# B and C of a state-space stage from one accumulation group of 128 output rows

## What was changed

B and C come from one accumulation group whose weights are their 128 columns, so that B lies in PSUM rows 0 to 63 and C in rows 64 to 127 of one bank. One tanh covers both and is written to `sq`, the tile into which the squares of y are written (only their sums are used). VectorE forms B and C from the two halves of it, both into rows 0 to 63 of their tiles. The tiles for B and C are declared with 128 rows, and rows 64 to 127 are cleared once before the stage; the products for G take all 128 rows. Since `sq` is shared, the joint tanh waits for the first square of the step, and the second square for B and C.

```diff
-        Bs = [ar.take(GT * P, D_STATE) for _ in range(2)]
-        Cs = [ar.take(GT * P, D_STATE) for _ in range(2)]
+        Bs = [ar.take(GT * P) for _ in range(2)]
+        Cs = [ar.take(GT * P) for _ in range(2)]
...
+        BC_th = sq
...
-                        act.activation(Bs[par], ps[0:D_STATE, b, 0:384], ACT.Tanh, scale=inv_in[0:D_STATE, 0:1])
-                        act.activation(Cs[par], ps[0:D_STATE, b + 1, 0:384], ACT.Tanh, scale=inv_in[0:D_STATE, 0:1]).then_inc(th_done, 1)
+                        at_least(act, sq_done, 3 * prv.n + 1)
+                        act.activation(BC_th, ps[:, b, 0:384], ACT.Tanh, scale=inv_in[:, 0:1]).then_inc(th_done, 1)
...
                     at_least(act, sq_done, 3 * prv.n + k)
+                    if k == 1 and valid(group):
+                        at_least(act, silu_done, 4 * (group.n + 1))
                     act.activation(sq, y[:, k, :], ACT.Square, accum_out=ssq[:, k:k + 1]).then_inc(sq_done, 1)
...
+            for half in (*Bs, *Cs):
+                dve.memset(half[D_STATE:P], 0.0)
             dve.memset(xE[DK1:E_ROWS], X_SCALE)
...
-                        dve.scalar_tensor_tensor(Bs[par], Bs[par], 1.0, ps[0:D_STATE, b, 0:384], ALU.add, ALU.mult)
-                        dve.scalar_tensor_tensor(Cs[par], Cs[par], 1.0, ps[0:D_STATE, b + 1, 0:384], ALU.add, ALU.mult).then_inc(silu_done, 1)
+                        for dst, at in ((Bs[par], 0), (Cs[par], D_STATE)):
+                            last = dve.scalar_tensor_tensor(dst[0:D_STATE], BC_th[at:at + D_STATE], 1.0, ps[at:at + D_STATE, b, 0:384], ALU.add, ALU.mult)
+                        last.then_inc(silu_done, 1)
...
-                            for i in range(2):
-                                c0 = PROJ + i * D_STATE
-                                last = nc.tensor.matmul(ps[0:D_STATE, b + i, 0:384], W[0:n, c0:c0 + D_STATE], T[0:n].rearrange("p k t -> p (k t)"),
-                                                        start=m == 0, stop=m == 4)
+                            last = nc.tensor.matmul(ps[:, b, 0:384], W[0:n, PROJ:IN_W], T[0:n].rearrange("p k t -> p (k t)"),
+                                                    start=m == 0, stop=m == 4)
```

## The computation

```python
zxbcdt = x_t @ W_in
z   = zxbcdt[:, :D_INNER]
xBC = silu(zxbcdt[:, D_INNER:D_INNER + CONV_CH] * w_last + conv_b)
Bm  = xBC[:, D_INNER:D_INNER + D_STATE]        # D_STATE = 64
Cm  = xBC[:, D_INNER + D_STATE:]
h = h * dA[:, :, None, None] + (dt[:, :, None] * x)[..., None] * Bm[:, None, None, :]
y = jnp.einsum('bhpn,bn->bhp', h, Cm) + D[None, :, None] * x
...
y = y * rsqrt(mean(y * y) + EPS) * norm_w      # the squares of y
```

## The kernel as it stood

| | before |
|---|---|
| median of 3 runs | 1672.37 us (1669.88 to 1677.16) |
| profiled execution, its time / its span | 1673.89 us / 1672.1 us |
| TensorE matmul busy | 1381.5 us (83%), 14831 instructions |
| VectorE busy | 1058.7 us (63%), 2841 instructions |
| ScalarE busy | 845.3 us (51%), 1480 instructions |
| GpSimd busy | 705.1 us (42%), 993 instructions |
| mean granted TensorE clock | 0.927 of full speed |

### Profiler output for the unedited kernel

How to read it: one execution, slowest core, us unless ns; L and a number is a source line. 1 busy time by engine, 2 the same in 40 slices (tenths; PEclk the granted TensorE clock), 3 DMA queues, 4 the chain that set the end, 5 groups by cost and what they waited for, 6 DMA issues and landing times.

```text
span 1672.1 us, 46102 instructions
## 1 busy us (share of the span) xinstructions
PE 1381.5 (83%) x14831; PEld 1213.9 (73%) x14832; DVE 1058.7 (63%) x2841; ACT 845.3 (51%) x1480; POOL 705.1 (42%) x993
## 2 busy tenths in 40 slices
PE   4792477889888888888871599999999999999996
PEld 3792256667666666666651289999999999999996
DVE  3564368888888888888875844455545444455543
ACT  1210346666666666666751245544444555554553
POOL 1000144566666666666542523333333333333331
PEclk9896688999999999999975589999999999999998
DMA  9984032321111111111130011111111111111110
GB/s 220 300 213 127 9 95 81 98 77 58 57 57 57 57 57 57 57 57 57 57 96 28 5 37 45 41 39 41 41 42 40 41 40 42 42 40 41 42 43 12
DMA packets 76563, 110.39 MB, mean 66 GB/s; under 512 B 8784, under 2 KB 62493, under 8 KB 76374
## 3 DMA queue, kind: packets, MB, share of 16 engines
q1 hardware_dynamic: 61256, 72.92, 14.8%
q0 software_dynamic: 12304, 34.28, 6.9%
q10 hardware_dynamic: 2944, 2.42, 0.7%
HBM read 80.56 MB, written 36.16 MB: 70 GB/s over the span
## 4 chain that ended last, share of the span: by engine, by line
PE 58%; DVE 12%; ACT 9%; issue 8%; POOL 1%; DMA 0%; DVEq 0%; ACTq 0%; POOLq 0%
PE ps L1564 20%; PE ps L1423 7%; PE ps L1584 6%; PE ps L1586 6%; PE ps L1585 6%; PE ps L1445 5%; PE ps L1573 2%; DVE arena L1091 2%; DVE arena L486 2%; PE ps L1427 1%; DVE arena L1076 1%; ACT arena L804 1%; DVE arena L1075 1%; PE ps L1504 1%; ACT arena L824 1%
## 5 line engine op out<-in xcount | busy, mean ns | idle before, releaser
L1564 PE MATMUL ps<-arena,w_all 128*128 128x128 f16 (+1 forms) x5820 | 348.7, 220 | 3.3 <-ACT arena L904 2.7
L904 ACT ACTIVATE arena<-ps,inv_h 128x768 f32<-128x768 f32 x194 | 172.8, 891 | 346.9 <-PE ps L1564 346.9
L1564 PEld LDWEIGHTS ps<-arena,w_all 128*128 128x128 f16 (+3 forms) x5820 | 337.1, 98 | 7.9 <-issue 5.6
L1584 PE MATMUL ps<-w_all,arena 128*128 128x192 f16 (+1 forms) x1164 | 287.2, 247 | 3.0 <-DVE arena L1347 2.9
L1586 PE MATMUL ps<-w_all,arena 128*128 128x192 f16 (+1 forms) x1164 | 287.3, 247 | 0.0
L1585 PE MATMUL ps<-w_all,arena 128*128 128x192 f16 (+1 forms) x1164 | 287.2, 247 | 0.0
L729 POOL DMA_INDIRECT out_dram<-arena x97 | 102.5, 1057 | 375.7 <-DVE arena L1342 361.3
L1340 DVE SCALAR_TENSOR_TENSOR arena<-ps,arena 128x192 f32<-128x192 f32 x97 | 40.5, 418 | 249.4 <-PE ps L1587 249.4
L1347 DVE SCALAR_TENSOR_TENSOR arena<-arena,g_scale 128x768 f16<-128x768 f32 x194 | 191.6, 1028 | 2.0 <-ACT arena L907 2.0
L907 ACT ACTIVATE arena<-arena,g_scale 128x768 f16<-128x768 f32 x194 | 181.4, 935 | 7.9
L1445 PEld LDWEIGHTS ps<-arena 128*128 128x128 f32 x1080 | 131.5, 195 | 42.9 <-DVE arena L486 23.3
(11 more groups left out here) (264 smaller groups left out, 2988.1 us busy)
## 6 DMA issues: line engine op xcount, KB each, us to landing
ffn_rows<-arena SPq DMA_DIRECT2D x30, 577.5 KB, 3.4
arena<-h_rows SPq DMA_DIRECT2D x60, 288.0 KB, 3.2
arena<-in_L_ffn_W_dram SPq DMA_DIRECT2D x18, 576.0 KB, 6.1
w_all<-in_x_dram SPq DMA_DIRECT2D x16, 588.0 KB
arena<-in_L_ffn_W_dram SPq DMA_DIRECT2D x18, 384.0 KB, 3.6
arena<-in_L_ffn_W_dram SPq DMA_DIRECT2D x36, 192.0 KB, 4.3
h_rows<-in_txt_dram POOLq DMA_DIRECT2D x1, 6144.0 KB, 34.2
h_rows<-w_all SPq DMA_DIRECT2D x16, 147.0 KB
```

The costliest lines, as they stand in the source:

```text
L904: act.activation(g32[i].rearrange("p (b f) -> p b f", b=2), ps[:, bank:bank + 2, 0:384], ACT.Gelu, scale=inv_h[:, 0:1]).then_inc(gelu_done ...
L1564: last = nc.tensor.matmul(o, lhs, r, start=m == 0, stop=m == 4)
L1584: nc.tensor.matmul(o, hi, wc(W2hi), start=c == 0, stop=False)
```

## Expected

The prediction took the sequence stage's chain through TensorE, VectorE and ScalarE as the bound, with VectorE close behind TensorE. Some 3 to 4 us saved, less at most about 1 us for clears, gave about -3 us: 1669.5 us, between 1661 and 1676.

## Timing with the edit

Slower: a run takes 1.2% more time than it did.

The changed kernel took 1694.49 us (median of 4 runs, 1686.97 to 1701.1) against 1674.76 us before (median of 4, 1669.88 to 1678.52). The ratio is 1.0122, with a 95% interval of 1.0088 to 1.0155: slower by 1.2%.

A forecast was written before the change was run, and what follows sets the result against it.

The forecast's parts named there:

- little of TensorE's saving would arrive: B and C products, thirty sequence-stage groups: ceiling about 13 us; VectorE under 0.3 us behind, so some 3 to 4 us arrive.
- The sum of about -3 us: Whole kernel: some 3 to 4 us saved in the groups, less at most about 1 us for four clears.
- the clears of unused rows: Four clears of unused rows, made once: cost at most about 1 us.
- the new waits on the shared scratch row: Joint tanh on first square, second square on B's and C's products: already met by work earlier in program order.
- a way to a slower kernel: GpSimd, started earlier, collides with VectorE at line 1208 (0.18 or 0.83 us): 20 us over thirty groups, 1692 us; slower: 0.08.
- an earlier tanh does not move VectorE: VectorE goes straight from the tile of y (line 1091, ending 608.59) into B's product at 608.67.

## Review

### Why the prediction was wrong

Predicted were 1669.5 us, no change to speak of; measured were 1694.49 us, 1.2% slower. The main cause is the order in which VectorE and GpSimd start the matrix M. In nine of 30 groups GpSimd came 0.05 us ahead of VectorE (before: in none), VectorE's tile took 2.58 us for 0.96, TensorE idled 2.02 us for it, and in seven of the nine its granted clock fell to 0.50 behind the gap. With GpSimd held back until VectorE's tile was done, and nothing else altered, the changed kernel took 1674.76 us, 1.0002 of the kernel before.

- That little of TensorE's saving would arrive, because VectorE is close behind: right as far as B and C go. VectorE goes from the tile of y into B without a pause after the change too, and its last product still releases TensorE's first one of the next group (617.22 and 617.27 us).
- The sum of about -3 us for the work itself: right in sign, as far as the runs tell. With the same wait, which lets VectorE go first, put into the kernel before and into the changed one, the times were 1680.35 and 1674.76 us, so about 6 us, if the wait costs as much in both. Of its terms, the clears of unused rows, put at 1 us at most, took 1.5 us.
- That the new waits on the shared scratch row cost nothing: nothing speaks against it. With the order held, the change with all its new waits is not slower than before, and in the changed kernel's trace ScalarE's 30 waits ahead of the squares are all put down to the tile of y, none to B and C.
- The step that failed: the sum put the collision of GpSimd with VectorE at nothing, and left it to a way to a slower kernel, "ScalarE's earlier results start GpSimd's work earlier, against VectorE's chain". That way named what happened, but it was given 8%, and it was priced on line 1208, which takes 0.18 or 0.83 us; that its 20 us is near the 19.7 us measured is luck. The collision came at M, where a single meeting costs 1.62 us of VectorE's time, and in nine groups, not thirty. The trace before showed how near it was. In the groups that turned, GpSimd's tile began 0.97 to 0.98 us behind VectorE's, which looks like a margin and is none: GpSimd's last small operation ahead of M began 0.05 us behind VectorE's tile (620.54 and 620.49 us) and stood until that tile was done. It had to come only some 0.2 us earlier to start before VectorE's decays were over (620.35 us); I looked only at what each engine's own work would gain.
- What hid it was the reading that an earlier tanh does not move VectorE. That holds for the tanh of B and C, but 7.4 us further on VectorE waited for the next group's first tanh (0.31 us before line 1074, at 616.04 us). In the changed kernel it did not wait there, and by way of VectorE's statistics GpSimd's small operation came 0.6 us earlier against the decays.
- The other half of the size was not in the prediction at all: TensorE's clock. With ten products for B and C again and one tanh, 1702.76 us, a group with GpSimd first took 22.42 us at a clock of 1.00, 1.2 us above its neighbour, but 25.46 us, with 23.08 us for the next group, where the clock fell to 0.80. By the same 1.2 us, nine groups are 11 us of the 25 us that the changed kernel lost in its 18 groups (an estimate); the rest goes with the low clock behind the gaps.
- That the clock fell because TensorE had less to do is not the cause: with the full number of products the kernel was slower still, and the kernel before, with only the order turned round, and more harshly, fell to a clock of 0.899 and took 1790.15 us. In the changed kernel with GpSimd held back the clock is 0.919, below the 0.927 of before, and it costs nothing: groups at 0.92 and at 1.00 both take 21.4 us.

What decides who comes first can be read from the traces. The first tanh of a group releases VectorE's products and then its statistics for the layer norm, and these release GpSimd's small operations. VectorE's decays, ahead of M, hang on something else: on the second tanh, and so on TensorE's projection, which starts once VectorE's last product of the step (line 1216, 1222 after) is done. Before, VectorE waited for the first tanh (0.31 to 0.33 us in each of the nine groups that were to turn); after, ScalarE has about half a microsecond less work in a group, and VectorE did not wait there. One group, in microseconds from the end of that last product (615.26 before, 617.22 after):

| | before | after |
|---|---|---|
| the first tanh ends | 0.55 | 0.29 |
| VectorE goes on behind it | 0.78 | 0.43 |
| VectorE's decays begin | 4.64 | 4.64 |
| VectorE's decays end | 5.09 | 5.09 |
| GpSimd's last small operation begins | 5.28 | 4.69 |

The rows of the first two lines, before and after:

```profile
615.23 0.58 ACT L804 ACTIVATE arena<-ps,inv_in 128x384 f32<-128x384 f32 x1
616.04 0.23 DVE L1074 TENSOR_SCALAR arena<-ps,inv_in 128x6 f32<-128x6 f32 x1 [0.31 <-ACT arena L804]
```

```profile
616.93 0.58 ACT L805 ACTIVATE arena<-ps,inv_in 128x384 f32<-128x384 f32 x1
617.65 0.23 DVE L1079 TENSOR_SCALAR arena<-ps,inv_in 128x6 f32<-128x6 f32 x1
```

Before, the small operation began behind the decays and met VectorE's tile of M. After, it began during the decays and ended 0.05 us behind them (622.36 and 622.31 us), and GpSimd's tile followed 0.02 us later, while VectorE took 0.12 us from the decays to its tile. This holds for every second group of the loop (8 to 26) in every run that added no wait to these groups: where the small operation began before the decays ended GpSimd was first, and where it began behind them VectorE was. In the groups between, GpSimd's sequencer runs a register instruction of 0.04 us ahead of M, and where the small operation ends 0.05 us behind the decays the tile follows 0.12 us later; there VectorE was first every time, unless it was made to wait. Either half of the change moves the small operation. With ScalarE's single tanh and TensorE's ten products GpSimd was first in ten groups (1702.76 us). With TensorE's shorter work and two tanh it was first in five (1693.48 us), but that kernel lost its time mostly otherwise: with GpSimd held back until VectorE's tile was done it still took 1694.93 us.

### What to carry to other kernels

Where two engines start on the same semaphore and can't work together, look in the trace which comes first and by how much. Measure the margin at the last thing that the loser does ahead of the meeting: the 0.98 us between the two tiles was made by the standing itself, and some 0.2 us on a small operation, far from the change, was all there was. Holding the order with one more wait cost 0.4% here, and not holding it 1.2%. A gap of 2 us on TensorE cost 1.2 us here where the clock held, and some 6 us over two groups where it fell behind the gap, so price a new gap with the groups behind it, at the lower clock.

### What the runs showed of the hardware

GpSimd's and VectorE's tiles of M, 128x768 in f32 with both inputs in SBUF, exclude each other: 0.96 us for VectorE when it comes first, 2.58 us when GpSimd started 0.05 us ahead. The Trainium skill, SBUF — State Buffer, section "Who interferes with whom", states that a VectorE instruction with two SBUF inputs contends with a GpSimd instruction that reads SBUF, and that the order of issue decides who blocks. The traces agree: ahead by 0.04 us or by 0.97 us, VectorE's tile took 0.96 us, and GpSimd's first tile, 1.82 us with VectorE out of the way, took 2.60 us when it came 0.04 us behind.

The exclusion also holds small work: GpSimd's 128x3 product took 0.45 us when it began 0.05 us behind VectorE's decays (L646, 621.91 us), 0.96 us behind VectorE's tile of M (L645 in the kernel before, 620.54 us), and 0.19 us where it began 0.03 us ahead of the decays (L645, 641.26 us).

TensorE's lower clock can last long after the gap that it followed. In the changed kernel, windows of 2 us behind another late tile of M:

```profile
715.00:717.00 2.00, 2.00 (x10) 1.66 (x10) 0.51 (x2) 0.00 (x0) 2.00 (x3) 0.50 0.00 0
...
725.00:727.00 2.00, 2.00 (x16) 2.00 (x16) 1.24 (x3) 0.00 (x0) 0.00 (x0) 0.50 0.00 0
727.00:729.00 2.00, 1.32 (x8) 1.04 (x6) 1.97 (x15) 1.72 (x4) 0.00 (x0) 0.73 0.00 0
```

The clock was at its lower level, 0.50 or 1.2 GHz, for some 13 us, with TensorE busy throughout; in the group at 616.76 us the same gap of about 2 us was followed by under 4 us of it, and in the group at 440.04 us by none. That difference, 24.84 against 23.05 and 22.30 us for the three groups, was not explained.
